# Rotary value groups in halves, the q projection of batch 1 later, and the maxima rows sent from two queues

## The diff under test

- A value group of the rotary phases (quads 0 to 7) is made in two halves of 256 columns, the first two slots earlier than before, the second at the old slot. Each half loads its weights (v) anew. Plain phases keep whole groups.
- In batch 1, the two projections for q (q_rope, q_swap) move from slots 8 and 10 to slots 22 and 24, and those for v from 22 and 25 to 8 and 13. What other engines do for them moves along, since their tables count from these slots.
- Each transpose of maxima moves one slot later (19 to 20 in its quad).
- Of the two transfers that place the rows of maxima, one is issued by ScalarE right after its copy; the other stays with SyncE.

The distance between score and shift (SHIFT_LAG) is 27 slots in both kernels.

```diff
--- before.py
+++ after.py
@@ -95,6 +95,14 @@
     return SHIFT_LAG + QUNITS * quad + QUAD * (tile + 1) + VALUE_LAG
 
 
+def value_steps(quad, tile):
+
+    at = value_slot(quad, tile)
+    if quad < B * QUADS:
+        return [(at - 2, quad, tile, slice(0, S // 2)), (at, quad, tile, slice(S // 2, S))]
+    return [(at, quad, tile, slice(0, S))]
+
+
 def heads_slot(p, gh):
 
     return value_slot(QUADS * p + 2 * gh + 1, NT - 1) + 1
@@ -108,10 +116,10 @@
 
     jobs = [(-20, "merge", 0), (-19, "xT", 0), (-18, "k_rope", 0), (-17, "k_swap", 0), (-16, "q_rope", 0),
             (-15, "q_swap", 0), (-14, "v0", 0), (-13, "v1", 0), (0, "xT", 1), (3, "k_rope", 1), (5, "k_swap", 1),
-            (8, "q_rope", 1), (10, "q_swap", 1), (22, "v0", 1), (25, "v1", 1)]
+            (8, "v0", 1), (13, "v1", 1), (22, "q_rope", 1), (24, "q_swap", 1)]
     for b in range(B):
         jobs += [(PLAIN_AT[b][0], "k_plain", b), (PLAIN_AT[b][1], "q_plain", b)]
-    jobs += [(QUNITS * n + 19, "max", n) for n in range(PHASES * QUADS)]
+    jobs += [(QUNITS * n + 20, "max", n) for n in range(PHASES * QUADS)]
     for k in range(OUTPUTS):
         p, half = min(k, PHASES - 1), k // PHASES
         jobs += [(heads_slot(p, gh) + OT_AFTER[p][gh] + half, f"oT{gh}", k) for gh in range(2)]
@@ -203,7 +211,7 @@
 
 
 def at_slot(table, slot):
-    return [(name, k) for at, name, k in table if at == slot]
+    return [entry[1:] for entry in table if entry[0] == slot]
 
 
 def need(eng, semaphore, value):
@@ -503,10 +511,9 @@
 
                 taken(sp, "max", n)
                 stand(sp)
-                for ab in range(2):
-                    row, at = HALF * ab + HROWS, 2 * (n % QUADS)
-                    sp.dma_start(qt[n // QUADS % 2][row:row + MROWS, at:at + 2, :],
-                                 max_rows[2 * MROWS * ab:2 * MROWS * (ab + 1), n % 2, :]).then_inc(max_landed, 16)
+                row, at = HROWS, 2 * (n % QUADS)
+                sp.dma_start(qt[n // QUADS % 2][row:row + MROWS, at:at + 2, :],
+                             max_rows[0:2 * MROWS, n % 2, :]).then_inc(max_landed, 16)
 
             store_parts(0)
             load_quads(0, range(1, QUADS))
@@ -563,13 +570,13 @@
                           kt[p % 2][row:row + ROWS, i // 2, 128 * tile:128 * tile + 128],
                           qt[p % 2][row:row + ROWS, i // 2, :], start=True, stop=True).then_inc(shifted, 1)
 
-            def value(quad, tile):
+            def value(quad, tile, part):
                 p, gh, w = quad // QUADS, quad % QUADS // 2, quad % 2
                 if p < B:
                     pe.wait_ge(weighed, QUNITS * quad + QUAD * (tile + 1))
                 else:
                     pe.wait_ge(clipped, NT * (quad - B * QUADS) + tile + 1)
-                if tile == 0:
+                if tile == 0 and part.start == 0:
                     taken(pe, "v0", p % B)
                     taken(pe, "v1", p % B)
                     if w == 0:
@@ -577,11 +584,13 @@
                         need(pe, o_copied, copies(OUTPUTS - 1 if p + 1 == PHASES else p, 0) if gh else
                              copies(p - 1, 1) if p else 0)
                 for j in range(QUAD):
-                    mm = pe.matmul(o_ps[32 * j:32 * j + 32, :],
+                    mm = pe.matmul(o_ps[32 * j:32 * j + 32, part],
                                    vt[p][:, tile, QUAD * gh + j, 16 * w:16 * w + 32],
-                                   weights[:, QUAD * (quad % 2) + j, tile, :],
-                                   start=(w == 0 and tile == 0), stop=(w == 1 and tile == NT - 1))
-                mm.then_inc(valued, 1)
+                                   weights[:, QUAD * (quad % 2) + j, tile, part],
+                                   start=(w == 0 and tile == 0 and part.start == 0),
+                                   stop=(w == 1 and tile == NT - 1 and part.stop == S))
+                if part.stop == S:
+                    mm.then_inc(valued, 1)
 
             def side(name, k):
                 n = JOB_NUMBER[name, k]
@@ -700,7 +709,7 @@
             pe.wait_ge(rows_blank, 1)
             wake(WAKE_FIRST)
             second = [(at + EXPERTS_STEP, name, k) for at, name, k in JOBS if name[:3] == "exp"]
-            values = [(value_slot(quad, tile), quad, tile) for quad in range(PHASES * QUADS) for tile in range(NT)]
+            values = [step for quad in range(PHASES * QUADS) for tile in range(NT) for step in value_steps(quad, tile)]
             for slot in range(FIRST_SLOT, END_SLOT):
                 if 0 <= slot < ALL_UNITS:
                     score(slot)
@@ -712,8 +721,8 @@
                     partner(slot + 1)
                 if 0 <= slot - SHIFT_LAG < ALL_UNITS:
                     shift(slot - SHIFT_LAG)
-                for quad, tile in at_slot(values, slot):
-                    value(quad, tile)
+                for quad, tile, part in at_slot(values, slot):
+                    value(quad, tile, part)
                 for name, k in at_slot(second, slot):
                     experts_end(name, k)
                 for name, k in at_slot(JOBS, slot):
@@ -743,6 +752,10 @@
                 need(act, max_landed, 2 * 16 * (n - 1))
                 act.activation(max_rows[:, n % 2, :], bank("max", n).bitcast(BF16)[0:4 * MROWS, 0:S],
                                ACT.Copy).then_inc(free("max", n), 1)
+                taken(act, "max", n)
+                row, at = HALF + HROWS, 2 * (n % QUADS)
+                act.dma_start(qt[n // QUADS % 2][row:row + MROWS, at:at + 2, :],
+                              max_rows[2 * MROWS:4 * MROWS, n % 2, :]).then_inc(max_landed, 16)
 
             def copy_o(k, gh):
                 p, at = output_of(k)
```

## What the kernel has to compute

```python
xn = _layernorm(x)
x = x + _L0_attn_ref(xn, ...) + _L0_ffn_ref(xn, ...)
# attention, in both branches
scores = jnp.einsum('bhqd,bhkd->bhqk', q, k) * scale
attn = softmax(scores)             # the plain one: exp(clip(s - max, -50, 50))
out = jnp.einsum('bhqk,bhkd->bhqd', attn, v)
...
x = _rmsnorm(src + sa, norm1_w)    # rotary branch only, then gates, top-2 experts, SwiGLU
out = x + (shared + routed).reshape(Bb, Tt, C)
return _rmsnorm(out, norm2_w)
```

## Baseline

| | before |
|---|---|
| time, median of 3 runs | 320.98 us (320.38 to 321.59) |
| profiled execution | 319.12 us, span 317.0 us on the slowest core |
| spans of the 8 cores | 313.3 to 317.1 us |
| PE busy | 273.5 us (86%) |
| DVE busy | 240.3 us (76%) |
| ACT busy | 200.8 us (63%) |
| POOL busy | 129.7 us (41%) |
| chain that ended last | PE 55%, POOL 15%, DVE 12%, ACT 8%, issue 8% |
| maxima (L890) | 256 of 683 ns |
| exponentials (L737) | 247 of 600 ns |
| value matmuls (L580) | 512 entries, 69.2 us busy in all |

### Profiler output for the unedited kernel

The page is one execution under the profiler, slowest core; times in us unless marked ns, Lnnn a source line. Parts: engine busy times, 40 slices in busy tenths (PEclk is TensorE's granted clock), DMA queues, the critical chain, the costliest instruction groups (busy, mean ns, idle before and its releaser), DMA issues.

```text
span 317.0 us, 4583 instructions; the slowest of 8 cores (313.3 to 317.1 us)
## 1 busy us (share of the span) xinstructions
PE 273.5 (86%) x1448; PEld 84.2 (27%) x1448; DVE 240.3 (76%) x389; ACT 200.8 (63%) x425; POOL 129.7 (41%) x247
## 2 busy tenths in 40 slices
PE   6958658999998999989998999997888789998894
PEld 2422123222222232232223332232223133222212
DVE  3654957778798779848977899887999588986562
ACT  1152126678778768866765767875765276878871
POOL 4998530021100105231353148564766304545620
PEclk9986958799999999999999999999999799999999
DMA  5165006251561330520011200000000000000100
GB/s 142 51 170 159 21 1 169 65 168 33 220 152 53 98 109 1 126 77 2 0 44 60 91 19 2 1 2 3 0 4 0 1 3 2 1 2 0 37 0 33
DMA packets 12719, 16.80 MB, mean 53 GB/s; under 512 B 2156, under 2 KB 9004, under 8 KB 12556
## 3 DMA queue, kind: packets, MB, share of 16 engines
q1 hardware_dynamic: 12696, 16.52, 18.3%
HBM read 9.40 MB, written 6.82 MB: 51 GB/s over the span
## 4 chain that ended last, share of the span: by engine, by line
PE 55%; POOL 15%; DVE 12%; ACT 8%; issue 8%; DMA 1%; POOLq 0%; DVEq 0%; ACTq 0%
PE o_ps L580 14%; PE score_ps L550 12%; PE shift_ps L562 6%; DVE negmax L890 6%; ACT weights L737 5%; PE side_ps L667 5%; PE side_ps L674 5%; PE side_ps L613 3%; PE side_ps L594 2%; PE side_ps L655 2%; POOL roped L1196 2%; DVE weights L949 2%; POOL xn L1127 2%; POOL hidden L1184 2%; PE side_ps L641 1%
## 5 line engine op out<-in xcount | busy, mean ns | idle before, releaser
L890 DVE TENSOR_REDUCE negmax<-score_ps 128x1 f32<-128x512 f32 x256 | 164.0, 683 | 50.3 <-PE score_ps L550 49.4
L737 ACT ACTIVATE weights<-shift_ps 128x512 f32<-128x512 f32 x247 | 139.3, 600 | 65.4 <-PE shift_ps L562 63.9
L562 PE MATMUL shift_ps<-qt,kt 64*128 64x512 bf16 x247 | 85.9, 387 | 10.8 <-ACT weights L737 10.3
L550 PE MATMUL score_ps<-kt,qt 64*128 64x512 bf16 x256 | 85.5, 395 | 6.7 <-DVE negmax L890 5.4
L580 PE MATMUL o_ps<-weights,vt 128*32 128x512 f32 x512 | 69.2, 612 | 2.8 <-ACT o_sb L753 1.1
L949 DVE TENSOR_SCALAR weights<-weights 128x2048 f32<-128x2048 f32 x31 | 43.7, 1412 | 5.6 <-ACT weights L737 5.6
L550 PEld LDWEIGHTS score_ps<-kt,qt 64*128 64x128 bf16 x256 | 19.8, 95 | 98.4 <-DVE negmax L890 66.6
L1142 POOL CAST max_parts<-negmax 128x16 bf16<-128x16 f32 x16 | 4.0, 248 | 80.9 <-DVE negmax L890 80.8
L1196 POOL TENSOR_TENSOR roped<-roped 128x512 f32<-128x512 f32 (+2 forms) x24 | 23.0, 957 | 24.9 <-ACT roped L823 23.6
L562 PEld LDWEIGHTS shift_ps<-qt,kt 64*128 64x128 bf16 x247 | 18.9, 93 | 33.8 <-ACT weights L737 28.8
L823 ACT ACTIVATE roped<-side_ps,gate 128x128 f32<-128x128 f32 x64 | 18.3, 370 | 5.1 <-PE side_ps L674 5.1
(11 more groups left out here) (140 smaller groups left out, 281.0 us busy)
## 6 DMA issues: line engine op xcount, KB each, us to landing
kt<-k_dram SPq DMA_DIRECT2D x30, 96.0 KB, 2.5
qt<-q_dram SPq DMA_DIRECT2D x30, 96.0 KB, 2.5
w_ffn_sb<-in_w_ffn_dram SPq DMA_DIRECT2D x1, 1797.0 KB, 8.3
k_dram<-k_parts SPq DMA_DIRECT2D x8, 192.0 KB, 3.0
q_dram<-q_parts SPq DMA_DIRECT2D x8, 192.0 KB, 3.2
k_dram<-k_parts SPq DMA_DIRECT2D x8, 128.0 KB, 2.4
q_dram<-q_parts SPq DMA_DIRECT2D x8, 128.0 KB, 2.7
x_in<-in_x_dram SPq DMA_DIRECT2D x2, 256.0 KB, 4.7
```

Source lines behind the costliest of these rows:

```text
L550: pe.matmul(score_ps[:, u % SCORE_BANKS, :], qt[p % 2][row:row + ROWS, i // 2, 128 * tile:128 * tile + 128], kt[p % 2][row:row + ROWS, i / ...
L562: pe.matmul(to, kt[p % 2][row:row + ROWS, i // 2, 128 * tile:128 * tile + 128], qt[p % 2][row:row + ROWS, i // 2, :], start=True, stop=Tru ...
L737: act.activation(weights[:, QUAD * (quad % 2) + j, tile, :], shift_ring(u)[0], ACT.Exp, scale=SCALE).then_inc(weighed, 1)
L890: dve.tensor_reduce(negmax[:, n % 2, tile, i % 2, i // 2:i // 2 + 1], score_ps[:, u % SCORE_BANKS, :], AX.X, ALU.max, negate=True).then_in ...
```

## A guess before measuring

The prediction saw the kernel bound by TensorE's 3.35 us wait at the start and by 1.06 us value groups holding up scores and shifts in the rotary phases. It summed 321 - 2.3 - 4 + 2 = 316.7 us, range 311 to 321.5.

## Timing with the edit

The kernel now needs 2.2% more time.

| | before | after |
|---|---|---|
| time | 320.7 us (319.4 to 321.6, 4 runs) | 326.0, 327.4 and 329.4 us |
| ratio, with its 95% interval | 1 | 1.0218 (1.0139 to 1.0297) |
| profiled execution, span of the slowest core | 319.1 us, 317.0 us | 327.4 us, 325.6 us |

The kernel became slower, by 2.2%.

The account below looks back on a forecast made before the run.

Parts of the forecast that it names:

- q and v of batch 1 moved: At the start: takes TensorE's 3.35 us wait off the path, less slow-clock matmuls and 2 us for q's conversion; net -2.3 us.
- rotary value groups in halves: Rotary phases: halves block only about 0.5 us at a time; 0.12 us for each of 32 groups, -4 us (nothing to -9).
- half of the rows sent by ScalarE: Maxima transfers: both run together but rarely arrive last; ScalarE waits and issues between exponentials, 0.12 us sixteen times, +2 us.
- strongest way to slower: Halves save little, q's conversion stops the first exponentials longer, ScalarE's extra wait is paid 16 times: 324 us; slower 0.15.

## Review

### Why the prediction was wrong

The main cause of the slowdown is the transfer that ScalarE issues. Each issue kept ScalarE from its exponentials for 0.73 us, 16 times; with both transfers put back on SyncE and all else as changed, the kernel took 318.6 us (ratio 0.9940) instead of 326 to 329 us (1.0218), which is 8.9 us (plus or minus 2.8), more than the whole loss of 7.0 us. Nearly all of it is lost in the rotary phases: of 9.2 us between the traces of the two kernels 1.4 fall in the plain ones, though half of the issues are there. The parts, in the order in which they were separated:

| step | predicted | measured |
|---|---|---|
| q and v of batch 1 moved | -2.3 us | -2.7 us (ratio 0.9917) |
| transposes of maxima one slot later | no term | +3.8 us (to 1.0036) |
| rotary value groups in halves | -4 us | -3.1 us (to 0.9940) |
| half of the rows sent by ScalarE | +2 us | +8.9 us (to 1.0218) |
| sum | -4.3 us | +7.0 us |

The start was right in mechanism and near in size. The forecast was that moving q of batch 1 behind the first maxima would free TensorE of a wait, and that q's conversion would give part of it back. The wait of 3.35 us ahead of the first maxima transposes went, and the first split of maxima came 4.2 us earlier. With only q and v moved the kernel took 317.7 us; its lead was 3.7 us at the first split and 2.9 us at the second, and q's conversion, now ahead of the first exponentials, stands between the two. That the conversion is what took the difference is read from the timeline and not separated.

The halves were right in direction and near in size. The forecast was that value groups in halves would let VectorE close its gap of 0.43 us in four maxima, for 0.12 us in each of 32 groups; the gap did close (in the first rotary phase VectorE had one gap of 0.42 us in 21 maxima, where the kernel before has one in every four), and measured are 3.1 us in all (plus or minus 1.4), or 0.10 us a group. The nearness is partly luck, as two things are in that number which the forecast had not seen. One is a stop: a head pair's first half, two slots early, has to wait until ScalarE has copied the last pair out of the one bank o_ps. TensorE stood 3.8 us there, in three stops of up to 1.3 us; with both transfers on SyncE and those first halves at the old slot as well the kernel took 315.7 us (0.9865), 2.4 us less (plus or minus 1.7). The other is that the halves were measured with the transposes of maxima already a slot later, and undid part of what that had cost: the weight loads' wait for the maxima fell from 3.8 us to 0.9. What the halves bring with the transposes at the old slot was not run. The columns stayed the same, but a half took 0.57 us in the chain and not half of the 1.00 us of a whole group.

The failed step is the price of ScalarE's issue, of which the forecast said: "ScalarE instead waits for its own copy and issues the transfer between exponentials: about 0.12 us sixteen times, +2 us". The wait for its own copy is as small as thought, 0.03 us. The issue is six times the estimate, 0.73 us. The number was in the rows: two transfers of 6 KB took SyncE's queue 1.56 us, so 0.7 to 0.8 us each, and the prediction read that as transfer time, which two queues could overlap, where it is time of the engine that issues. On SyncE it held up no computation; on ScalarE it takes the room of an exponential (0.60 us), and TensorE waited for the delayed ones: 9.7 to 10.1 us from 25 to 160 us, by core, against 5.1 to 5.5 with both transfers on SyncE. The page of the profile hides it, since an issue does not count as busy: ScalarE is busy for 201 us before and after.

The page DMA: Bandwidth & Descriptors of the Trainium skill says, under "Issuing engines are not separate DMA queues", that starting transfers from several engines "will only save the time on the sequencer it takes to initiate the DMA, which is usually small relative to the DMA itself". The first part agrees with the trace: what was saved is one issue on SyncE, 1.56 us for two against 0.76 us for one. For 6 KB the second part is no comfort here, with 0.73 us of issue on an engine whose unit of work is 0.60 us.

The cost of the issue is also not its length times 16, which would be 12 us, and it depends on the rest of the change. Added alone to the kernel before, it cost 3.8 us (323.6 us, 1.0120): there ScalarE's copy and issue fall into the idle time that a whole value group leaves, and an issue lengthens it from 0.25 to 0.80 us. On top of the rest of the change it cost 8.9 us: there the exponentials follow the copy at once, and an issue opens a gap of 0.80 us. The forecast added up parts that share one gap. Which part took the gap away, the halves or the later slot of the transposes, is not separated; with the later slot and whole groups the exponentials follow the copy at once as well.

Up to 2.7 of the 8.9 us go with TensorE's clock: near 140 us the granted clock was 0.82 on the slowest core, the lower level (1.2 GHz) in part of the stretch; a pair of matmuls of 1.12 us took 2.07 us, and one quad took 23.7 us instead of 21.0. That stretch was at 1.00 on all cores in every kernel with both transfers on SyncE. It was low on all cores in the two kernels that had the halves and ScalarE's issue, also where TensorE's stop at o_ps had been taken away (0.83 from 125 to 135 us). With the issue and whole groups in the old order, one core of eight had 0.83 from 125 to 135 us, behind a stop of 1.33 us for a delayed exponential, and the others had 1.00 behind a like stop. So in the profiled executions, one for each kernel, the low clock came only with ScalarE's issue, and on every core only with the new order too. Why it falls just there is open.

The step without a term is the transposes of maxima one slot later, from slot 19 of a quad to slot 20, which the forecast left out of its sum. Slot 20 is a value group's own slot. With that alone changed between two kernels, the time went from 317.7 to 321.7 us. The traces show two reasons, which were not separated: ScalarE's copy of the maxima moved out of the gap behind a value group and in among the exponentials, and the maxima landed so late that TensorE's weight loads waited five times for them from 25 to 160 us, 3.8 us in all, instead of once for 0.8. In the changed kernel that wait is gone from this stretch, so the second queue did bring the rows in sooner; with both transfers on SyncE, and the halves, it is 0.9 us. That is all the second queue had to win there, at 0.73 us of ScalarE for each transfer. What slot 20 costs with the halves in place was not run.

The forecast's strongest way to slower named ScalarE's extra wait paid 16 times, but at the same small price. Even its 324 us, which lay outside the range of up to 321.5 us, falls short of the measured 326 to 329.

### What to carry to other kernels

Price a transfer at the engine that issues it: read the duration of a DMA issue row as time in which that engine does nothing else, and compare it with the idle time that this engine has at that place. Even beside a gap the issue cost 3.8 us here. When one part of a change closes a gap and another relies on it, price them together; the same issue cost 8.9 us in the new order. Before a step is moved by "only one slot", look at what already stands in that slot on each engine that handles its result.

### What the runs showed of the hardware

- Issuing a transfer of 6 KB took ScalarE 725 ns at the least and 726 ns in the median (1337 ns at the longest of 16), and at 97 us of the changed kernel an exponential began 0.04 us behind the issue. SyncE needed about as long for the same transfer: 710 ns in the median of 32 in the kernel before.
- The issue is not in ScalarE's busy time, and the profile puts most of the idle time in front of the next exponential down to TensorE. Only the ACTq row between the two rows shows what the engine did.
- The granted clock near 125 to 155 us fell in part of the stretch on all 8 cores where the new order and ScalarE's issues came together, on one core of 8 (0.83 from 125 to 135 us) with ScalarE's issues in the old order, and on none where SyncE issued both transfers.
- A value half with 256 columns took 0.57 us in the chain, against 1.00 us for 512 columns: each half loads its weights again, and in all the value matmuls were busy for 77.3 us instead of 69.2.
